# Last iteration of a recurrent stage: ScalarE and GpSimd take the second half of each chunk, SP issues the stores

## The chip, the cores and the metric

The program runs on one core of one Trainium2 chip. The metric is the device time of one execution in microseconds (us). Before the change the median of 3 runs is 2860.79 us (2860.59 to 2861.35).

## The reference, cut to what matters

The input `x` has 128 graphs of 128 tokens of 128 channels in f32, 16,384 tokens in all. Four blocks follow each other, each as `x = x + block(layernorm(x))`: a masked attention within each graph, a feed-forward with eight experts, a second masked attention, and the one that the change touches, a recurrent feed-forward of 30 steps:

```
def step(h, _):
    h = h + 0.01 * jnp.tanh(h)
    h = h * jax.nn.sigmoid(h)
    h = _layernorm(h, ln_w, ln_b)
    h = jnp.einsum('bsc,dc->bsd', h, W) + b
```

The result of the 30 steps is added to `x` and is the output, 8.39 MB in f32.

## The kernel before, in words

`recurrent_ffn` holds the whole state in SBUF. It cuts the 128 tiles of 128x128 into 16 chunks of 8 tiles (128x1024), and each chunk into two units, halves of 4 tiles (128x512). All engines walk the same two loops, iterations `i` and chunks `c`, each with its own program; semaphores set the order between them. There is no planner: the order on each engine is the order in which its `body(i)` writes it.

In an iteration, TensorE (PE) multiplies a unit with the weight (`product`) into a PSUM bank of `p_y`; ScalarE (ACT) takes the tanh, VectorE (DVE) mixes it in (`mix`), ScalarE takes the SiLU; TensorE transposes the unit into `p_gt`, and VectorE takes its statistics. The layer norm's factor `rstd` is found for four chunks at a time by nine small steps on 128x32 values (the Newton chain, `newton` on VectorE and `newton_square` on ScalarE), spread over the following chunks by `PLACES` and `ACT_PLACES`. In all but the last iteration the factor then goes to DRAM as a row, SP reads it back spread over all partitions into `rb`, and GpSimd (POOL) multiplies a chunk with it (line 1368). In its first 16 iterations GpSimd also adds the last bias to one chunk of `x_sb` (line 1375, counted by `s_xb`).

The last call, `body(ITERS)`, is different. The statistics of the last two chunks and the last two Newton chains are still to be done in its first chunks. TensorE computes `last_product` (line 1527): four tiles of 128x128 a unit, two matmuls a tile, so that tokens come to lie on partitions. `p_y` has banks for two chunks; `bank_taken` holds a unit's product until the same unit of the chunk two before has been read. VectorE's `add_x(o, u)` (line 1443) reads the bank, multiplies with `rstd` and adds `x_sb`, in four instructions of 128x128 a unit, and writes one of eight buffers of `out_sb`, 128x512 each; it waits until the store that used that buffer eight units before has landed. ScalarE's `store(o, u)` (line 1595) waits for the sum and issues one DMA of 256 KB to the output; in the program these stores stand behind ScalarE's Newton steps of the same chunk. After the last store ScalarE waits for all landings, and the program ends. GpSimd has nothing to do in this call, and SP's program has ended in waits for its own broadcasts.

Of the kernel before, what the change touches and what calls it, by code (L numbers as in the profile page):

```python
# [17 lines left out]
ALU = mybir.AluOpType  # L18
ACT = mybir.ActivationFunctionType
AX = mybir.AxisListType  # L20
P = 128
# [1200 lines left out]
def recurrent_ffn(nc, env, x_sb, xn_sb, out_dram, ln_w, ln_b, w_dram, b_dram, N_TILES=128, ITERS=30):  # L1222
# [6 lines left out]
    GC = 4  # L1229
# [15 lines left out]
    with ExitStack() as ctx:  # L1245
# [47 lines left out]
        s_rb = [sem(f"row_spread_{n}") for n in range(2 * GC)]  # L1293
        s_gs = sem("g_scaled")
        s_xb = sem("x_biased")
        s_sum = sem("result_summed")
        s_out = [sem(f"result_stored_{n}") for n in range(OUTS)]

        cols = lambda u: slice(u * UNIT, (u + 1) * UNIT)
# [2 lines left out]
        def units(s, u):  # L1302
            return s * UNITS + u + 1

        def wait(eng, s, value):
            if not isinstance(value, int) or value > 0:
                eng.wait_ge(s, value)  # L1307
# [23 lines left out]
        with nc.Block() as block:  # L1331
            @block.sync
            def _(sp):
                sp.dma_start(w_rows[:], w_dram).then_inc(s_load, 16)
                sp.dma_start(lnw_bc[:], ln_w.rearrange("(a c) -> a c", a=1).broadcast_to([P, P])).then_inc(s_load, 16)
                sp.dma_start(lnb_bc[:], ln_b.rearrange("(a c) -> a c", a=1).broadcast_to([P, P])).then_inc(s_load, 16)
                sp.dma_start(b_col[:], b_dram.rearrange("(c a) -> c a", a=1)).then_inc(s_load, 16)

                def body(i):
                    for q in range(GROUPS):  # L1340
                        k, par, use = GROUPS * i + q, q % 2, (GROUPS // 2) * i + q // 2
                        sp.wait_ge(s_row, k + 1)
                        for j in range(GC):
                            wait(sp, s_rb[par * GC + j], 16 * use)
                        sp.dma_start(row_dram[par], rstd_row[:, par, :]).then_inc(s_dw[par], 16)
                        sp.wait_ge(s_dw[par], 16 * use + 16)
                        for j in range(GC):
                            wait(sp, s_gs, GC * (k - 2) + j + 1)
                            row = row_dram[par:par + 1, j * CT:(j + 1) * CT, :].rearrange("a t c -> a (t c)")
                            sp.dma_start(rb[:, par * GC + j, :],  # L1350
                                         row.broadcast_to([P, CHUNK])).then_inc(s_rb[par * GC + j], 16)

                body(0)
                with sp.Fori(1, ITERS - 1) as i:
                    body(i)
                for par in range(2):
                    sp.wait_ge(s_dw[par], 16 * SPREADS // 2)
                    for j in range(GC):
                        sp.wait_ge(s_rb[par * GC + j], 16 * SPREADS // 2)

            @block.gpsimd
            def _(pool):
                def scale(i, c):

                    q, j = c // GC, c % GC
                    buf = (q % 2) * GC + j
                    pool.wait_ge(s_rb[buf], 16 * ((GROUPS // 2) * (i - 1) + q // 2 + 1))
                    nc.gpsimd.tensor_tensor(g[:, c, :], g[:, c, :], rb[:, buf, :], ALU.mult).then_inc(s_gs, 1)  # L1368

                pool.wait_ge(s_prep, PREP)  # L1370
                with pool.Fori(1, CHUNKS + 1) as i:
                    for c in range(CHUNKS):
                        scale(i, c)
                    x_chunk = x_sb[:, bass.ds((i - 1) * CT, CT), :]
                    nc.gpsimd.tensor_tensor(x_chunk, x_chunk,
                                            bias_bc[:].rearrange("p (a c) -> p a c", a=1).broadcast_to([P, CT, P]),
                                            ALU.add).then_inc(s_xb, 1)
                with pool.Fori(CHUNKS + 1, ITERS) as i:
                    for c in range(CHUNKS):
                        scale(i, c)  # L1380

            @block.vector
            def _(dve):
# [47 lines left out]
                    if n is not None and live_group(k):  # L1431
                        newton(k, q, n)

                def add_x(o, u):

                    n, q = o * UNITS + u, o // GC
                    dve.wait_ge(s_y, units(SLOTS + o, u))
                    dve.wait_ge(s_nw, CHAIN * (ALL_GROUPS - GROUPS + q + 1))
                    dve.wait_ge(s_xb, CHUNKS)
                    wait(dve, s_out[n % OUTS], 16 * (n // OUTS))  # L1440
                    for t in range(UT):
                        tile = u * UT + t
                        ins = nc.vector.scalar_tensor_tensor(  # L1443
                            out=out_sb[:, n % OUTS, t * P:(t + 1) * P], in0=p_y[:, o % 2, tile * P:(tile + 1) * P],
                            scalar=rstd[:, q, o % GC * CT + tile:o % GC * CT + tile + 1], in1=x_sb[:, o * CT + tile, :],
                            op0=ALU.mult, op1=ALU.add)
                    ins.then_inc(s_sum, 1)

                def body(i):
                    for c in range(CHUNKS):  # L1450
                        s = CHUNKS * i + c
                        if live(s - 1):
                            mix(s - 1, (c - 1) % 2, 1)
                        elif last(i):
                            add_x(c - 1, 1)
                        newton_part(i, c, 0)
                        if live(s - 2):
                            statistics(s - 2, (c - 2) % CHUNKS, 0)
                        newton_part(i, c, 1)
                        if live(s):  # L1460
                            mix(s, c % 2, 0)
                        else:
                            add_x(c, 0)
                        if live(s - 2):
                            statistics(s - 2, (c - 2) % CHUNKS, 1)
                        newton_part(i, c, 2)
                        if first(i) and 2 <= c < 2 + len(weight_steps):
                            weight_steps[c - 2]()
# [25 lines left out]
                weight_steps = [scale_weight, centre_weight, sum_bias, spread_bias, take_weight]  # L1494
                link(nc.vector.memset(centre[:], -5.0 / 3.0))
                iterations(dve, body)
                add_x(CHUNKS - 1, 1)

            @block.tensor
            def _(pe):  # L1500
# [6 lines left out]
                def bank_taken(s, u):  # L1507

                    if isinstance(s, int) and s - 2 >= SLOTS:
                        pe.wait_ge(s_sum, units(s - 2 - SLOTS, u))  # L1510
                    else:
                        wait(pe, s_u, units(s - 2, u))

# [53 lines left out]
            def _(act):  # L1567
# [20 lines left out]
                    if n is not None and live_group(k):  # L1588
                        newton_square(k, q, n)

                def store(o, u):
                    n = o * UNITS + u
                    act.wait_ge(s_sum, n + 1)
                    tile = o * CT + u * UT
                    act.dma_start(out_v[:, tile:tile + UT, :],
                                  out_sb[:, n % OUTS].rearrange("p (t c) -> p t c", t=UT)).then_inc(s_out[n % OUTS], 16)

                def body(i):
                    col = 0.0 if first(i) else bias[:]
                    if isinstance(i, int) and i == 1:  # L1600
                        act.wait_ge(s_prep, PREP)
                    for c in range(CHUNKS):
                        s = CHUNKS * i + c
                        if live(s):
                            tanh(s, c % 2, 0, col)
                        if live(s - 1):
                            silu(s - 1, (c - 1) % CHUNKS, 1, 0.0 if isinstance(i, int) and s - 1 < CHUNKS else bias[:])
                        k, q = GROUPS * i + (c - 10) // GC, (c - 10) // GC % GROUPS
                        if c % GC == 2 and spread_group(k):

                            use = (GROUPS // 2) * (i + (c - 10) // GC // GROUPS) + q // 2
                            act.wait_ge(s_rt, k + 1)
                            wait(act, s_dw[q % 2], 16 * use)
                            nc.scalar.copy(rstd_row[:, q % 2, :], p_rt).then_inc(s_row, 1)
                        newton_part(i, c, 0)
                        if live(s):
                            tanh(s, c % 2, 1, col)
                            silu(s, c, 0, col)
                        newton_part(i, c, 1)
                        if last(i) and c:  # L1620
                            store(c - 1, 0)
                            store(c - 1, 1)


                act.wait_ge(s_prep, 1)
                iterations(act, body)
                store(CHUNKS - 1, 0)
                store(CHUNKS - 1, 1)
                for n in range(OUTS):
                    act.wait_ge(s_out[n], 16 * CHUNKS * UNITS // OUTS)  # L1630


def make_constants(nc, ident, ident_bf, minus_half):
# [59 lines left out]
```

## Time and profile before

| what | value |
|---|---|
| median of the runs | 2860.79 us |
| the profiled execution's own time | 2858.99 us |
| its span, from the first to the last instruction | 2857.1 us |
| busy share of the span: PE, DVE, ACT, POOL | 95%, 88%, 74%, 61% |
| output stores: count, size of each | 32, 256 KB |

The busy shares are means over four blocks with different limits. The last iteration fills only about the last 40 us of the span, so it is read from views of that stretch. In the timeline a row gives the start, the time, the engine, the line, the operation, out<-in with shapes and the count; several instructions in a row on one engine are merged, and the brackets give the idle time before them and what ended it. ACTq and SPq are the queues' own instructions, DMA issues among them.

### The profile page before, as it was taken

The numbers are of one execution on the slowest core, as the hardware profiler recorded it, in microseconds if no ns is written. First come the engines' busy times: TensorE is split into PE (matmuls) and PEld (weight loads), VectorE is DVE, ScalarE is ACT, GpSimd is POOL, SyncE is SP. The second block draws the span as 40 slices with busy tenths as digits, with TensorE's granted clock in tenths as the row PEclk, the third lists the DMA queues.
The fourth block names the chain that finished last, engine by engine and source line by source line (L and its number), as shares of the span: only waits on it lengthen the run. The fifth ranks groups of instructions, "written<-read, shape, count | busy, mean of one in ns | idle before, by whom it ended". The sixth has DMA issues, their size and how long they took to land. (4 is left out here: it accounts for less than half of the span.)

```text
span 2857.1 us, 69846 instructions
## 1 busy us (share of the span) xinstructions
PE 2727.0 (95%) x20703; PEld 1796.3 (63%) x20703; DVE 2522.4 (88%) x6982; ACT 2125.5 (74%) x4032; POOL 1741.4 (61%) x1152
## 2 busy tenths in 40 slices
PE   6999959999999799999996999999999999999999
PEld 3666638888888466666665555555555555555556
DVE  4999968888888577777777999999999999999999
ACT  4777734444444566666665999999999999999994
POOL 2667653333332233333321999999999988888882
PEclk9999989999999899999998999999999999999999
DMA  5000000000000000000000555555555555555555
GB/s 151 23 26 22 22 16 1 0 0 0 0 0 1 27 16 15 15 15 15 16 8 27 188 204 203 191 199 205 192 196 207 192 193 206 197 192 203 204 188 171
DMA packets 132585, 281.78 MB, mean 99 GB/s; under 512 B 11760, under 2 KB 69152, under 8 KB 132512
## 3 DMA queue, kind: packets, MB, share of 16 engines
q1 hardware_dynamic: 115616, 272.44, 27.7%
q10 hardware_dynamic: 16896, 8.39, 1.0%
q8 instruction: 43, 0.70, 0.1%
q14 instruction: 30, 0.25, 0.0%
HBM read 270.49 MB, written 10.29 MB: 98 GB/s over the span
## 5 line engine op out<-in xcount | busy, mean ns | idle before, releaser
L1368 POOL TENSOR_TENSOR xn_sb<-xn_sb,d_rb 128x1024 f32<-128x1024 f32 x464 | 1084.2, 2372 | 153.3 <-DMA d_rb<-d_rstd_rows 153.1
L1521 PE MATMUL d_p_y<-xn_sb,d_w_main 128*128 128x512 f32 x1856 | 952.6, 595 | 0.0
L1535 PEld LDWEIGHTS d_p_gt<-ident,xn_sb 128*128 128x128 f32 x3840 | 438.9, 140 | 559.5 <-ACT xn_sb L1575 416.8
L1400 DVE BATCH_NORM_STATS2 d_stats<-d_p_gt 128x6 f32<-128x256 f32 x1920 | 718.6, 413 | 0.0
L1575 ACT ACTIVATE xn_sb<-d_th,d_bias 128x512 f32<-128x512 f32 x928 | 666.8, 719 | 11.7 <-DVE d_th L1393 0.9
L1393 DVE SCALAR_TENSOR_TENSOR d_th<-d_th,d_p_y 128x512 f32<-128x512 f32 x960 | 640.6, 667 | 4.1 <-ACT d_th L1571 3.9
L1571 ACT ACTIVATE d_th<-d_p_y,d_bias 128x512 f32<-128x512 f32 x928 | 625.5, 674 | 0.0
L1535 PE MATMUL d_p_gt<-ident,xn_sb 128*128 128x128 f32 x3840 | 583.7, 275 | 9.8 <-DVE d_stats L1400 8.6
L1103 DVE SCALAR_TENSOR_TENSOR x_sb<-m_p_y,m_combine,x_sb 128x128 f32 (+1 forms) x1024 | 311.4, 343 | 68.8 <-PE m_p_y L1145 52.2
L1192 ACT ACTIVATE m_hidden<-m_p_h,m_cols 128x512 f32<-128x512 f32 x256 | 176.5, 689 | 225.9 <-PE m_p_h L1137 225.9
L371 DVE TENSOR_REDUCE a_row_max<-a_p_s 128x4 f32<-128x512 f32 x384 | 238.1, 682 | 88.1 <-PE a_p_s L509 87.9
L237 POOL TENSOR_TENSOR a_rstd<-a_var,minus_half 128x4 f32<-128x4 f32 x64 | 65.9, 1030 | 383.6 <-DVE a_var L350 379.0
L1521 PEld LDWEIGHTS d_p_y<-xn_sb,d_w_main 128*128 128x128 f32 x1856 | 280.1, 191 | 6.2 <-issue 4.3
L1145 PEld LDWEIGHTS m_p_y<-m_w_sb,m_hidden 128*128 128x128 f32 x2048 | 266.3, 191 | 25.7 <-issue 3.8
L1145 PE MATMUL m_p_y<-m_w_sb,m_hidden 128*128 128x128 f32 x2048 | 271.1, 275 | 0.0
L733 ACT COPY a_prob_t<-a_p_w 128x512 f32<-128x512 f32 x224 | 132.7, 593 | 178.2 <-PE a_p_w L516 178.2
L738 ACT ACTIVATE a_prob<-a_p_s 128x512 f32<-128x512 f32 x384 | 201.4, 600 | 58.6 <-PE a_p_s L546 56.6
L388 DVE RECIPROCAL a_rden<-a_p_y 128x512 f32<-128x512 f32 x64 | 214.6, 3353 | 20.5 <-PE a_p_y L554 20.5
L995 POOL TENSOR_TENSOR m_ratio<-m_euler,m_gap 128x4 f32<-128x4 f32 x32 | 32.3, 1008 | 211.8 <-DVE m_gap L1055 211.8
L516 PE MATMUL a_p_w<-ident,a_prob 128*128 128x128 f32 x896 | 143.3, 282 | 1.4 <-ACT a_prob_t L733 1.2
L240 POOL TENSOR_SCALAR a_mask<-a_adj_in 128x512 bf16<-128x512 int32 x64 | 123.7, 1933 | 18.1 <-DMA a_adj_in<-in_adj_dram 9.2
L1135 PE MATMUL m_p_h<-m_xt_hi,m_w_lo 128*128 128x512 f32 x256 | 123.0, 480 | 0.0
(210 smaller groups left out, 3921.7 us busy)
## 6 DMA issues: line engine op xcount, KB each, us to landing
d_rb<-d_rstd_rows SPq DMA_DIRECT2D x464, 512.0 KB, 5.5
a_adj_in<-in_adj_dram SPq DMA_DIRECT2D x64, 256.0 KB, 2.9
out_dram<-d_out_sb ACTq DMA_DIRECT2D x32, 256.0 KB, 2.6
d_rstd_rows<-d_rstd_row SPq DMA_DIRECT2D x116, 16.0 KB, 1.4
m_w_sb<-in_L_ffn_w_dram SPq DMA_DIRECT2D x2, 512.0 KB
x_sb<-in_x_dram SPq DMA_DIRECT2D x1, 256.0 KB, 2.8
a_w_raw<-in_L_gnn_Wq_dram SPq DMA_DIRECT2D x2, 64.0 KB, 2.1
a_w_raw<-in_L_gnn_Wk_dram SPq DMA_DIRECT2D x2, 64.0 KB, 2.1
```

Source lines behind the costliest of these rows:

```text
L371: last = nc.vector.tensor_reduce(out=row_max[:, t], in_=p_s[:, t], axis=AX.X, op=ALU.max)
L388: nc.vector.reciprocal(rden[:], p_y[:]).then_inc(s_rden, 1)
L738: nc.scalar.activation(prob[:, t], p_s[:, t], ACT.Exp, scale=EXP_SCALE).then_inc(s_exp, 1)
L1103: last = nc.vector.scalar_tensor_tensor(out=x_tile, in0=p_y[:, e % 2, t, :], scalar=combine[:, par, t, e:e + 1], in1=x_tile, op0=ALU.mult, ...
L1145: last = nc.tensor.matmul(p_y[:, e % 2, t, :], hidden[:, e % 2, t * P:(t + 1) * P], w2_sb[:, e, :], start=True, stop=True)
L1368: nc.gpsimd.tensor_tensor(g[:, c, :], g[:, c, :], rb[:, buf, :], ALU.mult).then_inc(s_gs, 1)
L1393: nc.vector.scalar_tensor_tensor(out=th[:, b, cols(u)], in0=th[:, b, cols(u)], scalar=0.01, in1=p_y[:, b, cols(u)], op0=ALU.mult, op1=ALU. ...
L1400: ins = nc.vector.bn_stats(stats[:, q % 2, (j * CT + t) // 2].rearrange("p a s -> p (a s)"), p_gt[:, t * P:(t + 2) * P].rearrange("p (a c) ...
L1521: nc.tensor.matmul(p_y[:, c % 2, cols(u)], w_main[:], g[:, c, cols(u)], start=True, stop=True).then_inc(s_y, 1)
L1535: ins = nc.tensor.transpose(p_gt[:, t * P:(t + 1) * P], g[:, c, t * P:(t + 1) * P], ident[:])
L1571: nc.scalar.activation(th[:, b, cols(u)], p_y[:, b, cols(u)], ACT.Tanh, bias=col).then_inc(s_th, 1)
L1575: nc.scalar.activation(g[:, c, cols(u)], th[:, c % 2, cols(u)], ACT.Silu, bias=col).then_inc(s_g, 1)
```

## The change

In the last iteration the two halves of a chunk are treated differently. VectorE keeps `add_x` for the first half of each chunk only. For the second half, ScalarE reads the bank and multiplies with `rstd` into `out_sb` (`scale_result`, four activations `Copy` of 128x128 with the scale from a pointer), and GpSimd adds `x_sb` in place, one instruction of 128x512 a chunk, at the end of its program. SP issues all 32 stores, in the order of chunks and halves, and waits for their landings at the end; ScalarE issues none. TensorE's wait for a free bank is for VectorE in first halves and for ScalarE in second halves.

```
-        s_sum = sem("result_summed")
+        s_sum = sem("first_half_summed")
+        s_scaled = sem("second_half_scaled")
+        s_add = sem("second_half_summed")
...
             @block.sync
...
+                for o in range(CHUNKS):
+                    for u in range(UNITS):
+                        n, tile = o * UNITS + u, o * CT + u * UT
+                        sp.wait_ge(s_add if u else s_sum, o + 1)
+                        sp.dma_start(out_v[:, tile:tile + UT, :],
+                                     out_sb[:, n % OUTS].rearrange("p (t c) -> p t c", t=UT)).then_inc(s_out[n % OUTS], 16)
+                for n in range(OUTS):
+                    sp.wait_ge(s_out[n], 16 * CHUNKS * UNITS // OUTS)
...
             @block.gpsimd
...
+                pool.wait_ge(s_xb, CHUNKS)
+                for o in range(CHUNKS):
+                    n = o * UNITS + 1
+                    half = out_sb[:, n % OUTS].rearrange("p (t c) -> p t c", t=UT)
+                    pool.wait_ge(s_scaled, o + 1)
+                    nc.gpsimd.tensor_tensor(half, half, x_sb[:, o * CT + UT:(o + 1) * CT, :], ALU.add).then_inc(s_add, 1)
...
             @block.vector
...
-                        elif last(i):
-                            add_x(c - 1, 1)
...
-                            add_x(c, 0)
+                            add_x(c)
...
-                add_x(CHUNKS - 1, 1)
...
             @block.tensor
...
-                        pe.wait_ge(s_sum, units(s - 2 - SLOTS, u))
+                        pe.wait_ge(s_scaled if u else s_sum, s - 2 - SLOTS + 1)
...
             @block.scalar
...
-                def store(o, u):
...
+                def scale_result(o):
+
+                    u, n, q = 1, o * UNITS + 1, o // GC
+                    act.wait_ge(s_y, units(SLOTS + o, u))
+                    act.wait_ge(s_nw, CHAIN * (ALL_GROUPS - GROUPS + q + 1))
+                    wait(act, s_out[n % OUTS], 16 * (n // OUTS))
+                    for t in range(UT):
+                        tile = u * UT + t
+                        ins = nc.scalar.activation(out_sb[:, n % OUTS, t * P:(t + 1) * P], p_y[:, o % 2, tile * P:(tile + 1) * P],
+                                                   ACT.Copy, scale=rstd[:, q, o % GC * CT + tile:o % GC * CT + tile + 1])
+                    ins.then_inc(s_scaled, 1)
...
-                        if last(i) and c:
-                            store(c - 1, 0)
-                            store(c - 1, 1)
+                        if last(i):
+                            scale_result(c)
...
-                store(CHUNKS - 1, 0)
-                store(CHUNKS - 1, 1)
-                for n in range(OUTS):
-                    act.wait_ge(s_out[n], 16 * CHUNKS * UNITS // OUTS)
```

## Rows read from the trace of the kernel before

**Rows 1.** Windows: stretch, length, busy us of each engine, clock, DMA share, GB/s.
```profile
core 0: us, PE busy (x) PEld busy (x) DVE busy (x) ACT busy (x) POOL busy (x), PEclk, DMA share, GB/s
2831.00:2836.00 5.00, 5.00 (x40) 4.48 (x38) 5.00 (x21) 0.00 (x0) 0.00 (x0) 1.00 0.98 276
2836.00:2841.00 5.00, 5.00 (x41) 4.67 (x40) 5.00 (x21) 0.00 (x0) 0.00 (x0) 1.00 0.79 218
2841.00:2846.00 5.00, 5.00 (x40) 4.68 (x40) 5.00 (x21) 0.00 (x0) 0.00 (x0) 1.00 1.02 288
2846.00:2851.00 5.00, 5.00 (x41) 4.73 (x40) 5.00 (x20) 0.00 (x0) 0.00 (x0) 1.00 0.92 259
```
**Rows 2.** The chain of waits from 2816 us to the end, by line.
```profile
by line: DVE d_out_sb L1443 67.0%; issue 9.0%; DVE d_stats L1400 7.1%; DVE d_th L1393 2.8%; DVEq L1307 2.6%; DVE d_rstd L1423 0.9%; DVE d_p_nw L1418 0.7%; DVE d_rstd L1420 0.7%; DVEq L1331 0.6%; DVE d_p_nw L1410 0.3%; DVE d_rstd L1416 0.1%
```
**Rows 3.** Timeline of the last iteration, the rows of the argument.
```profile
2818.24 0.21 ACT L1582 ACTIVATE d_y<-d_rstd 128x32 f32<-128x32 f32 x1
...
2819.93 1.14 DVE L1443 SCALAR_TENSOR_TENSOR d_out_sb<-d_p_y,d_rstd,x_sb 128x128 f32<-128x128 f32 x4
...
2820.55 1.95 PE L1527 MATMUL d_p_y<-d_w_main,xn_sb 128*128 128x128 f32 x16
...
2822.75 0.77 DVE L1400 BATCH_NORM_STATS2 d_stats<-d_p_gt 128x6 f32<-128x256 f32 x2
...
2823.42 1.13 DVE L1443 SCALAR_TENSOR_TENSOR d_out_sb<-d_p_y,d_rstd,x_sb 128x128 f32<-128x128 f32 x4
2824.45 0.21 DVE L1410 TENSOR_SCALAR d_p_nw<-d_stats 128x32 f32<-128x32 f32 x1
...
2824.70 0.19 DVE L1416 TENSOR_SCALAR d_rstd<-d_p_nw 128x32 int32<-128x32 int32 x1
...
2824.92 0.23 ACT L1582 ACTIVATE d_y<-d_rstd 128x32 f32<-128x32 f32 x1 [6.47 <-DVE d_rstd L1416]
...
2825.98 25.32 PE L1527 MATMUL d_p_y<-d_w_main,xn_sb 128*128 128x128 f32 x192 [0.22 <-DVE d_out_sb L1443]
...
2831.40 22.82 DVE L1443 SCALAR_TENSOR_TENSOR d_out_sb<-d_p_y,d_rstd,x_sb 128x128 f32<-128x128 f32 x88
```
**Rows 4.** Groups by line and shape, whole span: count, busy us, mean ns, idle before.
```profile
L1368 POOL TENSOR_TENSOR xn_sb<-xn_sb,d_rb 128x1024 f32<-128x1024 f32 x464 | 1084.2, 2372 | 153.3 <-DMA d_rb<-d_rstd_rows 153.1
...
L285 POOL TENSOR_TENSOR a_proj_n<-a_proj_n,a_beta 128x512 f32<-128x512 f32 x32 | 40.8, 1274 | 2.5
...
L1375 POOL TENSOR_TENSOR x_sb<-x_sb,d_bias_bc 128x1024 f32 x16 | 38.0, 2372 | 0.0
L1015 POOL TENSOR_TENSOR x_sb<-x_sb,m_xn 128x512 f32 x28 | 35.9, 1281 | 58.1 <-DVE m_xn L1088 58.1
L250 POOL TENSOR_TENSOR a_centred_r<-x_sb,a_stats_r 128x512 f32<-128x512 f32 x32 | 33.5, 1048 | 0.0
...
L1571 ACT ACTIVATE d_th<-d_p_y,d_bias 128x512 f32<-128x512 f32 x928 | 625.5, 674 | 0.0
...
L1571 ACT ACTIVATE d_th<-d_p_y 128x512 f32<-128x512 f32 x32 | 18.7, 584 | 16.4 <-PE d_p_y L1516 16.4
...
L773 ACT ACTIVATE a_xn<-x_sb,a_offset,a_rstd 128x128 f32<-128x128 f32 x32 | 13.1, 482 | 0.0
...
L1527 PE MATMUL d_p_y<-d_w_main,xn_sb 128*128 128x128 f32 x256 | 33.8, 285 | 1.2 <-DVE d_out_sb L1443 1.2
```
**Rows 5.** The tile `d_out_sb`: its store issues (ns min/median/max, first and last start), and landings.
```profile
L1595 ACTq DMA_DIRECT2D out_dram<-d_out_sb x32: 378/379/1097, 2819.3 to 2854.2; - x32
...
DMA to landing us min/median/max: 2.3/2.6/4.3
```
**Rows 6.** Timeline of ScalarE in the first block: three of line 773.
```profile
104.85 1.25 ACT L773 ACTIVATE a_xn<-x_sb,a_offset,a_rstd 128x128 f32 x3
```
**Rows 7.** Waits of SP's queue from 2800 us to the end.
```profile
SPq L1331 <- PEq L1331: 55.6, 1, 55.6
```
**Rows 8.** DMA queues from 2836 to 2838 us: packets, MB, share.
```profile
q8 instruction: 1, 0.02, 5.2%
```

More of the change, by code:

```diff
@@ L1432, in newton_part, with add_x @@
                         newton(k, q, n)
-                def add_x(o, u):
-                    n, q = o * UNITS + u, o // GC
+                def add_x(o):
+                    u, n, q = 0, o * UNITS, o // GC
                     dve.wait_ge(s_y, units(SLOTS + o, u))
@@ L1589, in newton_part @@
                         newton_square(k, q, n)
-                def store(o, u):
[L1592 to L1596, printed above, removed]
+                def scale_result(o):
[8 more added lines that the diff above has]
+                    ins.then_inc(s_scaled, 1)
                 def body(i):
```

## The prediction

> **What bounds the kernel now.** I read the windows of the last 40 us first, because the edit touches nothing before them. In every window from 2831 us on VectorE (DVE) is busy for the whole stretch, ScalarE (ACT) and GpSimd (POOL) do nothing, and the DMA engines move 218 to 288 GB/s at a share of 0.79 to 1.02 [rows 1]. The reader is to see two things there: one engine is full while two stand idle, and the store stream is not far behind. The chain of waits confirms the first: from 2816 us on, 67% of it is line 1443, the `add_x` of VectorE [rows 2]. The timeline gives the pace. The last 88 of the 128 instructions of line 1443 take 22.82 us, so one starts every (22.82 - 0.34)/87 = 0.258 us and a half chunk of four every 1.03 us [rows 3]. Thirty-two half chunks at that pace are 33 us, and TensorE follows them: its last 192 matmuls take 25.32 us, 0.131 us each, while 16 that had no wait took 1.95 us, (1.95 - 0.285)/15 = 0.111 us each, 0.285 being one alone [rows 3, 4]. So one half chunk costs TensorE 8 x 0.111 = 0.89 us when nobody holds it up, 1.78 us a chunk, against VectorE's 2.07.
>
> The last store is issued at 2854.2; with the least landing time, 2.3 us [rows 5], it has landed at 2856.6, and the span ends 0.5 us later, at 2857.1.
>
> **VectorE's half.** The change takes 64 of the 128 instructions off VectorE: 16 half chunks of 1.03 us, 16.5 us. VectorE then needs 1.03 us of every 1.78 us that TensorE takes, so it no longer sets the pace, and the gain is what the next limit allows.
>
> **ScalarE's half.** It gets 64 scalings of 128x128 out of PSUM with a pointer for the scale. No row has this form. The nearest is line 773, the same size with two pointers: 482 ns each, and three in 1.25 us, so a pitch of (1.25 - 0.482)/2 = 0.384 us [rows 4, 6]. A tanh of 128x512 with a pointer bias takes 674 ns and without one 584 [rows 4], so a pointer is worth 0.09. I take 0.294 us pitch and 392 ns for the last, 3 x 0.294 + 0.392 = 1.27 us a half chunk; the ends are 0.9 (a straight line between 128x32 at 0.21 and 128x512 at 0.674 gives 0.305 for the last, and I let the others follow at 0.2) and 3 x 0.384 + 0.482 = 1.63. All are below 1.78, so ScalarE doesn't pace the stage either; it adds its time once, behind the last product. The 32 store issues leave this engine, and it no longer holds stores back while it waits for VectorE's Newton step, as in the 6.47 us idle ahead of 2824.92 [rows 3].
>
> **GpSimd's half.** It adds 16 pieces of 128x512 f32 in SBUF. The same operation took 1274 ns (line 285) and 1281 ns (line 1015) [rows 4]; I take 1.28. It is idle here, so this too costs only once, at the end, as long as it stays under 1.78. Bounds: 1.05 us would be the quickest two-input row of this size (line 250) and 2.37 the 128x1024 add of line 1375 [rows 4].
>
> **The queues.** SP did nothing in the last 55.6 us but wait for the end [rows 7], so its queue holds the 32 stores alone. An issue took 0.38 us on ScalarE's queue [rows 5]; two a chunk are 0.76 of 1.78, so issuing doesn't pace SP. In order it waits for VectorE's half, then GpSimd's half of a chunk. So the first half of chunk o+1 can't leave before GpSimd is done with chunk o: stores leave in pairs. The final wait for all landings moves from ScalarE to SP at no cost. GpSimd's wait for its own bias adds was met long before. TensorE's wait for a free bank now names ScalarE for second halves; a bank has two chunks, 3.56 us of TensorE work, against 1.27 of ScalarE, so it stays hidden.
>
> **Sum by TensorE.** Its two unwaited products from 2820.55 are those of chunk 2. From there 28 half chunks: 2820.55 + 27 x 0.89 + 1.06 = 2845.6. Then ScalarE 1.3, GpSimd 1.28: last store issued at 2848.2, landing 2.3, end 0.5: 2851.0, that is 6.1 us less.
>
> **Sum by the store stream.** 32 stores of 256 KB: at the 288 GB/s of the one window with a share above 1 [rows 1], 262,144 bytes take 0.91 us, or 1.82 a chunk, against TensorE's 1.78. So the stores are the slower of the two, and what matters is when they start to run without a gap. VectorE's order decides that. `add_x` of (0, second) at 2819.93 and of (1, second) go, 1.03 us each, so the Newton start at 2824.45 moves up by 2.06 to 2822.4; it needs the statistics of 2822.75, now 2821.7, done 0.77 later: 2822.5 [rows 3]. Its second step follows 0.25 later and takes 0.19; ScalarE's square, 0.23, is done at 2823.2. Behind it stands the scaling of chunk 2: 2824.5, GpSimd 2825.8. That store lands at 2828.1. It is the 6th; from there each is ready before the one ahead is through, so 26 more follow at 0.91: 2851.8, with the end 2852.3.
>
> One more cost: instruction fetches use the same engines. One of them took 5.2% of 16 engines over 2 us, 1.66 us of one engine [rows 8], and the 5 us around it moved 218 GB/s, the least of all from 2831 on [rows 1]. Before, the stream had slack to make this up; now it has none. A store is through only when its slowest engine is. I take 0.5 us, between 0 (the fetch falls on a gap) and 1.66. So 2852.8 against 2857.1: 4.3 us less.
>
> The profiled execution took 2858.99 us, 1.9 more than its span, and the median of the runs is 2860.79. I subtract from the median: 2856.5.
>
> **Rivals.**
> *TensorE sets the end* (chance 0.18). If the stores run quicker than 288 GB/s, the first sum holds: 2860.79 - 6.1 = 2854.7. For it: the stream's short windows vary, and TensorE and stores lie within 2% of each other. Against: the share of 1.02 says that all 16 engines were taken at 288 [rows 1]. The Trainium skill (DMA: Bandwidth & Descriptors, section Specifications) gives some 358 GB/s as a core's limit to HBM; by that a store would take 0.73 us and this rival would hold, but no window of this stage comes near it.
>
> *ScalarE paces* (0.12). If its short instructions don't overlap at all, a half chunk costs 4 x 0.482 = 1.93 us, more than 1.78. Sixteen from 2818.45, when ScalarE is free [rows 3], end at 2849.3; with GpSimd and the store 2853.4, 3.7 less: 2857.1. Against: line 773 did overlap [rows 6].
>
> *GpSimd is slowed and paces* (0.08), the other side. The first scaling is done at 2819.7; sixteen adds of p each and 2.8 us behind the last end at 2822.5 + 16p, which passes 2857.1 from p = 2.16. At 2.37 us the span is 2860.4, 3.3 more: 2864.1. From p = 2.52 it would be over 0.2%. For it: VectorE, ScalarE and the stores all work in SBUF beside it, which it has not had in this mix. Against: lines 285 and 1015 kept 1.27 to 1.28 [rows 4], and line 1368, beside VectorE, ScalarE and the broadcasts, took no more per element (2372/1024 = 2.3 ns) than they (2.5). The Trainium skill (GPSIMD Engine Reference, section Engine selection) speaks against the change: it puts elementwise work on VectorE and calls GpSimd about twice as slow for two inputs. Twice 1.03 is 2.06, and by that the end would be 2855.5, an estimate: only 1.6 less. The rows at 1.28 say otherwise.
>
> **How the numbers follow.** The store stream has 0.62. Its own range is 2855 to 2858: faster stores at one end, two fetches in the way at the other. With 0.18 at 2854.7, 0.12 at 2857.1 and 0.08 from 2859 up to 2866, the range is 2854.2 to 2859.8. A measurement of this kernel can tell about 0.2%, 5.7 us, from no change: under 2855.1 is faster. The TensorE case and the lower edge of the stream's lie there, 0.18 + 0.06 = 0.24. Slower by as much needs GpSimd at over 2.5 us, or a stream at two thirds of its pace: 0.06. Between: 0.70.
>
> **What would show it.** In the windows after 2830 us VectorE should fall to some 60% busy, ScalarE to 70%, GpSimd to 70%, with the DMA share near 1.0 throughout at 285 to 292 GB/s. Time from issue to landing should grow from a median of 2.6 to 3 us and more. If it stays at 2.3 to 2.6, the stream isn't the bound. The scalings should take 0.35 to 0.48 us, the adds 1.28. TensorE's pitch should be 0.111 with next to no wait for a bank, its last matmul at about 2845.6. GpSimd adds of over 1.8 us, a table load on ScalarE ahead of the first scaling, or a time above 2858 would make the prediction wrong.

## The result, and the profile after

The changed kernel takes 2856.34 us (median of 20 runs, 2853.84 to 2857.57), against 2860.44 us (2857.93 to 2861.86) for the kernel before in as many runs. The ratio is 0.9985 with a 95% interval of 0.9978 to 0.9992, so by the ratio it is faster by 4.3 us, with 2.3 to 6.3 as the interval; the two medians are 4.1 apart. The forecast was 2856.5, 4.3 us less than the 2860.79 of its own three runs. That it comes within 0.2 us is luck: the interval alone reaches 2 us to either side.

The profiled execution has a span of 2854.0 us, only 3.1 less than before. The other 1.2 us lie ahead of the last iteration, which began that much later in this execution: in the ten profiles of this study the last iteration begins anywhere between 2813.6 and 2818.2 us. So I count a **tail**, from the first weight load (LDWEIGHTS) of the last product to the end of the span. First the kernel before, then the one after, in the timeline (start, time, engine, line, operation):

```profile
2814.77 0.41 PEld L1527 LDWEIGHTS d_p_y<-d_w_main,xn_sb 128*128 128x128 f32 x3
```
```profile
2816.00 0.30 PEld L1540 LDWEIGHTS d_p_y<-d_w_main,xn_sb 128*128 128x128 f32 x2
```

The tail was 2857.1 - 2814.77 = 42.3 us and is 2854.0 - 2816.00 = 38.0 us: 4.3 us less, within the part of the program that was changed.

The windows of the changed kernel (stretch, length, busy us of each engine with counts, clock, DMA share, GB/s):

```profile
2825.00:2830.00 5.00, 4.96 (x44) 4.77 (x43) 4.28 (x18) 3.79 (x16) 3.67 (x3) 1.00 0.90 253
2831.00:2836.00 5.00, 5.00 (x47) 5.00 (x46) 3.02 (x12) 3.45 (x12) 3.47 (x3) 1.00 1.03 290
2836.00:2841.00 5.00, 5.00 (x47) 5.00 (x47) 3.06 (x12) 3.15 (x12) 3.81 (x3) 1.00 0.94 265
2841.00:2846.00 5.00, 5.00 (x48) 5.00 (x47) 3.38 (x12) 3.09 (x12) 3.59 (x3) 1.00 1.01 286
2846.00:2851.00 5.00, 1.26 (x12) 1.07 (x10) 1.13 (x4) 1.80 (x7) 2.74 (x3) 1.00 1.02 288
```

Beside [rows 1] VectorE has gone from full to 3.02 to 3.38 of 5 us, and ScalarE and GpSimd are busy for 62 to 76%. In three of the four windows from 2831 us on the DMA engines stand at a share of 1 and 286 to 290 GB/s, even in the last, where TensorE is done after 1.26 us. The window of 2836 to 2841 has 0.94 and 265; there the prediction, which wanted 285 to 292 throughout, missed. What waits for what has turned round:

```profile
L1540 PE MATMUL d_p_y<-d_w_main,xn_sb 128*128 128x128 f32 x256 | 29.7, 275 | 0.0
...
L1396 POOL TENSOR_TENSOR d_out_sb<-d_out_sb,x_sb 128x512 f32<-128x512 f32 x16 | 20.3, 1269 | 21.8 <-ACT d_out_sb L1612 21.7
L1459 DVE SCALAR_TENSOR_TENSOR d_out_sb<-d_p_y,d_rstd,x_sb 128x128 f32<-128x128 f32 x64 | 18.3, 361 | 7.0 <-PE d_p_y L1540 6.9
L1612 ACT ACTIVATE d_out_sb<-d_p_y,d_rstd 128x128 f32<-128x128 f32 x64 | 18.3, 370 | 8.1 <-PE d_p_y L1540 8.1
```

In these groups by line (count, busy us, mean ns, idle before and its releaser) VectorE and ScalarE now wait for TensorE, and TensorE's multiplications (MATMUL) for nobody; one weight load waits 0.2 us for VectorE. Before, TensorE waited for line 1443 [rows 4]. The chain of waits follows the same engines, TensorE 67.7% where VectorE had 67.0% [rows 2]:

```profile
by line: PE d_p_y L1540 67.7%; PE d_p_gt L1548 6.2%; POOLq L1333 3.2%; POOL d_out_sb L1396 3.2%; ACT d_out_sb L1612 2.9%; PE d_p_y L1534 2.2%; issue 1.9%
```

That chain is a trap for the reader: its last pieces are GpSimd's, which is done with its last add at 2849.8, and the 4 us from there to the end don't appear in it, because a store's time in a DMA queue is no instruction. The stores themselves show it (issue time ns min/median/max, first and last start; then landing):

```profile
L1366 SPq DMA_DIRECT2D out_dram<-d_out_sb x32: 372/592/1790, 2820.6 to 2849.8; - x32
...
DMA to landing us min/median/max: 2.3/3.6/4.8
```

Against [rows 5] the median landing has gone from 2.6 to 3.6 us, and an issue, which took 0.38 us when the queue was free, takes 0.592 in the median. The last one lasted 0.89, close to the 0.91 us in which a store drains.

### The profile page after: what moved, and what is told of

It reads as the page before. It is cut to its first block and busy times, and to the rows that moved or that the text cites. A ratio compares the mean times of both kernels' runs of the same rounds, so it can differ in the third digit from the quotient of the medians.

```text
span 2854.0 us, 69721 instructions
## 1 busy us (share of the span) xinstructions
PE 2713.7 (95%) x20574; PEld 1797.4 (63%) x20703; DVE 2508.5 (88%) x6918; ACT 2147.8 (75%) x4096; POOL 1761.5 (62%) x1168
## 5 line engine op out<-in xcount | busy, mean ns | idle before, releaser
L1416 DVE BATCH_NORM_STATS2 d_stats<-d_p_gt 128x6 f32<-128x256 f32 x1920 | 963.6, 669 | 0.0
L1409 DVE SCALAR_TENSOR_TENSOR d_th<-d_th,d_p_y 128x512 f32<-128x512 f32 x960 | 886.5, 923 | 4.1 <-ACT d_th L1584 3.9
```

Source lines behind the costliest of these rows:

```text
L1409: nc.vector.scalar_tensor_tensor(out=th[:, b, cols(u)], in0=th[:, b, cols(u)], scalar=0.01, in1=p_y[:, b, cols(u)], op0=ALU.mult, op1=ALU. ...
L1416: ins = nc.vector.bn_stats(stats[:, q % 2, (j * CT + t) // 2].rearrange("p a s -> p (a s)"), p_gt[:, t * P:(t + 2) * P].rearrange("p (a c) ...
```

## The experiments

All tails are counted as above (the expectations say first matmul, which starts 0.1 us behind the first weight load); times are medians, and the kernel before, run beside them, had 2860.59 us.

| run | last iteration begins | span | tail | time |
|---|---|---|---|---|
| before | 2814.77 | 2857.1 | 42.3 | 2860.4 to 2860.6 |
| after | 2816.00 | 2854.0 | 38.0 | 2856.34 |
| wide_rows | 2813.58 | 2849.9 | 36.3 | 2854.27 |
| half_bytes | 2817.64 | 2853.7 | 36.1 | 2854.79 |
| pool_twice | 2817.85 | 2864.7 | 46.8 | 2865.95 |
| vector_adds | 2817.09 | 2856.6 | 39.5 | 2858.49 |
| sp_only | 2817.42 | 2859.7 | 42.3 | 2861.01 |
| act_stores | 2814.64 | 2852.6 | 38.0 | 2857.27 |
| late_newton | 2818.22 | 2855.5 | 37.3 | 2856.51 |
| adds_first | 2816.87 | 2855.0 | 38.1 | 2857.32 |

A single kernel's time has an interval of 2 to 3 us to either side here, so differences under that are read from the tails, which are one profile each. How far the tail of one kernel moves from profile to profile was not measured; the pairs that should agree do so within 0.1 us (before and sp_only, after and act_stores).

**Is it the stores? Larger pieces (wide_rows).**

```
-        sp.dma_start(out_v[:, tile:tile + UT, :],
-                     out_sb[:, n % OUTS].rearrange("p (t c) -> p t c", t=UT)) ...
+        sp.dma_start(out_rows[:, n, :], out_sb[:, n % OUTS]) ...
```

with `out_rows = out_dram.rearrange("(o g) (q t) c -> (g q) o (t c)", g=UT, t=UT)`.

> The changed kernel, but each store writes its 128x512 to 128 rows of 2 KB in the output instead of 512 rows of 512 B; the same 8.39 MB, to other places. The tail is counted from the first matmul of the last product to the end of the span: 42.3 us before, 38.0 after. Theory 'store stream': the stream at 0.91 us a store sets the end because of its 512 B pieces. With 2 KB pieces a store takes under 0.89 us, landing times fall back to about 2.3 us, and the end follows the last GpSimd add: tail 36.5 us, time 2855 us. Rival 'rate is not of the piece': the DMA engines stay at 290 GB/s whatever the piece, tail 38.0, time 2856.3. Rival 'TensorE sets the end already': no difference, and landing times as in the changed kernel.

The tail is 36.3 us, 1.7 less than after, with every engine's work unchanged. Ratio to before 0.9981 (0.9971 to 0.9990).

```profile
2834.00:2839.00 5.00, 5.00 (x48) 5.00 (x47) 3.02 (x12) 3.42 (x12) 3.45 (x4) 1.00 0.85 320
2839.00:2844.00 5.00, 5.00 (x47) 5.00 (x46) 3.02 (x12) 3.18 (x12) 3.77 (x3) 1.00 0.79 296
```
```profile
L1367 SPq DMA_DIRECT2D out_dram<-d_out_sb x32: 332/384/656, 2818.2 to 2847.4; - x32
DMA to landing us min/median/max: 2.0/2.3/3.8
```

In the windows the engines move 296 to 320 GB/s at a share of 0.79 to 0.85, where the changed kernel moved 286 to 290 at 1; landing is back at 2.3 us, and issues at 0.384. So the rate of 290 GB/s belonged to the way the stores were cut: 16 engines at 290 GB/s are one piece of 512 B per engine every 28 ns. The edit changes the order of addresses along with the length of the pieces, and no run separates the two. With the stream out of the way the end is set by TensorE and what follows its last product: scaling, add, one landing, 0.5 us. The Trainium skill (DMA: Bandwidth & Descriptors, section Specifications) puts the least transfer for line rate at 512 B. The run differs: 512 B pieces held the stores to 290 GB/s, and 2 KB pieces, in their other order, moved more at a lower share.

**Half the bytes (half_bytes).**

```
-        sp.dma_start(out_v[:, tile:tile + UT, :], ...)
+        sp.dma_start(out_v[:, tile:tile + UT // 2, :],
+                     out_sb[:, n % OUTS, 0:UNIT // 2].rearrange("p (t c) -> p t c", t=UT // 2)) ...
```

> The changed kernel, but each of the 32 stores writes only the first half of its tiles, 128 KB, in the same 512 B pieces; half of the output is left out. Theory 'store stream': the DMA share falls to about 0.5, each store lands some 1.9 us after its issue, and the end follows the last GpSimd add: tail 36.2 us against 38.0. Rival 'TensorE, ScalarE and GpSimd set the end already': only the last landing gets shorter, by some 0.45 us, tail 37.5.

36.1 us, and the stream at half load:

```profile
2833.00:2838.00 5.00, 5.00 (x47) 5.00 (x46) 3.02 (x12) 3.28 (x12) 3.46 (x4) 1.00 0.51 144
```

Both ways of unloading the stream end at the same place, near the TensorE sum of the prediction, 36.2 us into the tail. That it is so near is partly luck: the last store is issued at 33.8 us where the sum has 33.4, and it lands in 2.0 and 1.8 us instead of 2.3. So the store stream costs the changed kernel 1.7 to 1.9 us over what TensorE, ScalarE and GpSimd need.

**How much room GpSimd has (pool_twice).**

```
...
+                    nc.gpsimd.tensor_tensor(spare[...], half, x_sb[...], ALU.add).then_inc(s_spare, 1)
                     nc.gpsimd.tensor_tensor(half, half, x_sb[...], ALU.add).then_inc(s_add, 1)
```

> The changed kernel with every GpSimd add done twice (once into a spare tile), so that a half chunk costs GpSimd 2.54 us. Theory 'GpSimd has room up to the pace of TensorE, and decides from 2.16 us on': now GpSimd sets the pace, sixteen times 2.54 from 4.9 us into the tail, store and end 2.8: tail 48.3 us, 6 us over before, time 2866.5. Rival 'GpSimd slows the others through SBUF': the single adds get longer than 1.27 us and the tail is longer still, over 50 us. Rival 'GpSimd is off the path': tail 38 to 40.

46.8 us and 2865.95: slower than before, ratio 1.0019 (1.0009 to 1.0029). GpSimd, which after its first add waits for nobody in this run, decides the stage at 2.45 us a half chunk, about twice its price, and then the change is a loss. Where between 1.27 and 2.45 that begins was not measured; the prediction's 2.16 stays an estimate. The expected 48.3 was 1.5 too high, because adds without a gap start closer together than they last:

```profile
2833.73 1.29 POOL L1401 TENSOR_TENSOR d_out_sb<-d_out_sb,x_sb 128x512 f32<-128x512 f32 x1
2834.96 1.28 POOL L1400 TENSOR_TENSOR d_spare<-d_out_sb,x_sb 128x512 f32<-128x512 f32 x1
2836.18 1.29 POOL L1401 TENSOR_TENSOR d_out_sb<-d_out_sb,x_sb 128x512 f32<-128x512 f32 x1
```

The pitch is 1.22 us at a recorded 1.28. Work of VectorE, ScalarE and the stores beside it didn't lengthen the adds.

**The adds on VectorE (vector_adds).**

```
+                            add_x(c)
+                            if c:
+                                add_second(c - 1)
...
```

`add_second` is VectorE's `tensor_tensor` of 128x512 behind the wait for `s_scaled`; GpSimd's loop is gone.

> The changed kernel, but VectorE adds x to the scaled second halves (one 128x512 add a chunk, behind the next chunk's first half) and GpSimd does nothing. Theory 'store stream': VectorE has room (1.03 + 0.65 of 1.78 us a chunk), the add itself gets shorter than 1.27 us, and the end stays with the stores: tail 37.7 to 38.5 us. Theory of the rule that elementwise work belongs on VectorE: the shorter add shows in the end, tail 37.3 or less. Rival 'VectorE becomes the pace again': tail over 39.

The add got shorter, 683 ns against 1269, and the end came later: 39.5 us (ratio to before 0.9991, 0.9982 to 1.0001). My 37.7 to 38.5 missed, and so did the rule; the last rival has the number, but not by the pace. From 2840 to 2845 us TensorE is full, VectorE has 0.7 of 5 us free and the stream runs at its limit; it is from 2826 to 2831 us that VectorE is nearly full, TensorE short of work and the stream at 215 GB/s (windows):

```profile
2826.00:2831.00 5.00, 4.13 (x37) 3.94 (x36) 4.72 (x18) 3.69 (x15) 0.00 (x0) 1.00 0.74 215
2840.00:2845.00 5.00, 5.00 (x47) 5.00 (x46) 4.32 (x15) 3.13 (x12) 0.00 (x0) 1.00 1.01 288
```

The timeline puts it down to VectorE's order in the first chunks: the add of a chunk now stands behind the first half of the next one. The add of chunk 1 so comes behind the first half of chunk 2, and that behind the first steps of the Newton chain; the fourth store leaves 10.95 us into the tail, against 8.0 in the changed kernel. No run put the adds in another place on VectorE.

```profile
ACT d_y L1598 <- DVE d_rstd L1426: 2.6, 1, 2.6
ACT d_out_sb L1615 <- DMA out_dram<-d_out_sb: 2.1, 3, 1.4
PEld d_p_y L1543 <- DVE d_out_sb L1453: 1.1, 1, 1.1
```

In these waits (us in total, times, longest) ScalarE waits 2.6 us for the Newton step, 2.0 after the change, and TensorE loses 1.1 us on a bank once. The sixth store, with which the gapless run begins in the changed kernel, leaves at 2829.78, 12.7 us into the tail, against 2826.99, 11.0, in the changed kernel; 1.7 us later, and the end is 1.5 later. The Trainium skill (GPSIMD Engine Reference, section Engine selection) puts such adds on VectorE, GpSimd being about twice as slow; the time per add agrees (1269 against 683 ns), but GpSimd waits 0.5 us a chunk for ScalarE in the changed kernel, so its speed isn't what the stage needs.

**SP alone (sp_only): the kernel before, with the stores on SP.**

```
-                        if last(i) and c:
-                            store(c - 1, 0)
-                            store(c - 1, 1)
+                        sp.wait_ge(s_sum, n + 1)
+                        sp.dma_start(out_v[:, tile:tile + UT, :], ...)
...
```

> The kernel before with one part of the change: SP issues all stores and waits for them; VectorE still adds both halves of every chunk, ScalarE and GpSimd get nothing. Theory: VectorE's 0.258 us an instruction sets the end, so the early stores leave sooner but the last one doesn't: tail (first matmul of the last product to the end) 42.0 to 42.4 us against 42.3 before, time within 0.5 us of before. Rival 'the stores held up on ScalarE's queue cost time': tail 41.5 or less.

42.3 us, and a ratio of 0.9999 (0.9990 to 1.0009): nothing, as expected. The third to the seventh store leave sooner, the last one doesn't, since VectorE's line is still 68.6% of the chain.

**The split alone (act_stores): the changed kernel, with the stores on ScalarE.**

```
                             scale_result(c)
+                            if c:
+                                store(c - 1, 0)
+                                store(c - 1, 1)
...
```

> The changed kernel with the stores left on ScalarE, two issues behind each scaling, for the chunk before. Theory: an issue costs ScalarE 0.38 us and more when the queue is full (0.84 to 0.89 us each on SP at the end of the changed kernel), so ScalarE needs 1.04 + 2 x 0.4 or more and the waits between, about 1.95 us a chunk, and becomes the pace: tail 39 to 40.5 us against 38.0. Rival 'the issuing queue does not matter': 38.0. Rival 'backpressure of the stream holds ScalarE fully': over 42.

38.0 us, as in the changed kernel (ratio to before 0.9987, 0.9978 to 0.9997): the rival held, and my expectation of 39 to 40.5 missed. The timeline of ScalarE and its queue shows why:

```profile
2829.86 0.37 ACT L1610 ACTIVATE d_out_sb<-d_p_y,d_rstd 128x128 f32<-128x128 f32 x1 [0.64 <-PE d_p_y L1532]
2829.86 0.38 ACTq L1599 DMA_DIRECT2D out_dram<-d_out_sb  x1
2830.12 0.62 ACT L1610 ACTIVATE d_out_sb<-d_p_y,d_rstd 128x128 f32<-128x128 f32 x2
2830.60 0.41 ACTq L1599 DMA_DIRECT2D out_dram<-d_out_sb  x1
2830.62 0.38 ACT L1610 ACTIVATE d_out_sb<-d_p_y,d_rstd 128x128 f32<-128x128 f32 x1
```

An issue runs beside an activation, so it isn't added to it, and ScalarE still idles 0.64 us a chunk waiting for TensorE. The two parts together settle it, to the 0.1 us of the tails: all of the gain is the split of the halves, none of it the move to SP. The Trainium skill (Trainium Kernel Development and Optimization, section Key Constraints) says that DMAs of all issuing queues run on the same 16 engines and another queue saves only issue time; these two runs agree, at 0 us.

**An earlier start of the stream (late_newton).** In the changed kernel the second half of chunk 2 waits on ScalarE for a Newton step of the last group, which nobody needs before chunk 12:

```profile
2824.35 0.23 ACT L1595 ACTIVATE d_y<-d_rstd 128x32 f32<-128x32 f32 x1 [1.99 <-DVE d_rstd L1432]
2824.49 1.13 ACT L1612 ACTIVATE d_out_sb<-d_p_y,d_rstd 128x128 f32<-128x128 f32 x4
```

The edit, on VectorE and ScalarE alike:

```
                 def newton_part(i, c, place):
+                    if last(i) and c >= 2:
+                        c -= GC
+                        if c < 2:
+                            return
```

> The changed kernel with the last group's Newton chain, needed only from chunk 12 on, four chunks later (chunks 6 to 9 instead of 2 to 5 of the last iteration, on VectorE and ScalarE). Theory 'the stream's gapless run begins with the second half of chunk 2, which waits 2.0 us on ScalarE for a Newton step': that half is ready 0.7 us earlier and the end moves with it: tail 37.3 us against 38.0. Rival 'the end hangs on later stores or on fetches': 38.0.

37.3 us. The sixth store leaves 10.3 us into the tail instead of 11.0, and the end moves by as much. The time, 2856.51 at 0.9982 (0.9973 to 0.9991), can't tell 0.7 us from the changed kernel; as far as the tail goes it is the better version, 1.0 us above the 36.3 without the stream's limit. Its stores land 0.9 us apart from the second one on (9.1 us into the tail), so the stream now runs without a gap nearly from its start. The sixth issue marks the start of that run in the changed kernel; in vector_adds it is the fourth store, landing at 13.3 us.

**Adds before statistics (adds_first).**

```
...
                         newton_part(i, c, 0)
+                        if last(i):
+                            add_x(c)
                         if live(s - 2):
                             statistics(s - 2, (c - 2) % CHUNKS, 0)
...
-                        else:
-                            add_x(c)
```

> As the one with the late Newton chain, and in the last iteration VectorE does the first half of chunks 0 and 1 before the statistics that stood ahead of it. Theory: the first stores leave 0.7 to 1.0 us earlier, so that the stream's early gaps shrink; tail 36.8 to 37.2 us against 38.0. Rival 'TensorE loses it again, as its transposes wait for the statistics': tail 37.3 to 38, with new idle of TensorE ahead of the transposes of 0.6 us.

38.1 us (ratio to before 0.9986, 0.9977 to 0.9995): the rival held, just above its 37.3 to 38. TensorE's transposes wait for the statistics that were put back, and the scaling of chunk 1 waits for TensorE:

```profile
2821.52 0.63 PE L1552 MATMUL d_p_gt<-ident,xn_sb 128*128 128x128 f32 x4 [0.80 <-DVE d_stats L1416]
...
2823.08 1.14 ACT L1620 ACTIVATE d_out_sb<-d_p_y,d_rstd 128x128 f32<-128x128 f32 x4 [1.51 <-PE d_p_y L1544]
```

The first store left 0.7 us earlier, the sixth at 2827.82, 10.95 us into the tail, no sooner than in the changed kernel. One early store bought nothing here.

Taken together, the tail minus the time of the sixth issue is 27.0 us in the changed kernel, 27.0 in act_stores and late_newton, 27.1 in adds_first and 26.8 in vector_adds. The prediction's stream sum from that store on was 2.3 + 26 x 0.91 + 0.5 + 0.5 = 27.0: least landing, 26 stores, the fetch and the end.

## Why the prediction held, point by point

- **VectorE stops being the bound.** Shown: its share fell to 60 to 68%, TensorE waits for it only once, 0.2 us.
- **ScalarE 1.27 us a half chunk.** Measured: 370 ns each, four in 1.15 us, so a pitch of (1.15 - 0.37)/3 = 0.26 where I took 0.294; the term was 0.12 us too long. It idles ahead of most chunks, so the rival "ScalarE paces" is out.
- **GpSimd 1.28 us.** Measured 1.269. "GpSimd is slowed" is out for the changed kernel; pool_twice shows that it would decide the stage at 2.45.
- **TensorE.** Its last product was to end at 2845.6, 30.8 us into the tail; in wide_rows, half_bytes and the changed kernel it ends at 31.3. The step missed by 0.4 us. 0.3 of that comes with the one wait for VectorE's first half of chunk 2, for which I had no term: in late_newton, where TensorE doesn't wait for it, the product ends at 31.0. In the changed kernel it hides behind the stores.
- **The store stream.** The sixth store was to leave at 2825.8, 11.0 us into the tail; it leaves at 11.0. On the way two small misses cancel: ScalarE's square was done at 8.6 us instead of 8.4, and the scaling behind it was shorter than I took it. The sixth store lands at 13.3 and the last at 37.5, both as forecast. That the stream sets the end is shown by wide_rows and half_bytes, which take its limit away and leave 36.1 to 36.3, and by late_newton, where the end moves with its start.
- **The 0.5 us for instruction fetches.** The size is roughly right. In the window of 2836 to 2841 the stream made 265 GB/s where 290 was its rate, 5 x (1 - 265/290) = 0.4 us, and one store issue took 1.79 us there:

```profile
2836.01 1.79 SPq L1366 DMA_DIRECT2D out_dram<-d_out_sb  x1
```

One fetch falls between 2830 and 2852 us. That it is the cause of the dip is argued from coincidence, though from ten: in each of the ten profiles a fetch of 16 KB starts 18.5 to 23.2 us into the tail, and the longest gap between two landings behind the sixth store, 2.0 to 3.0 us, begins within 0.9 us of it. No run took a fetch away. What such a gap costs in the end varies. Behind it stores land 0.75 us apart for a while and win most of it back; about 0.3 us stays in the changed kernel, about nothing in act_stores and vector_adds.
- **"It no longer holds stores back."** The prediction listed this beside ScalarE's half without a price. It is worth nothing: with SP's issues alone (sp_only) the end doesn't move, and without them (act_stores) the gain is whole.

The likeliest case came, and the change lies inside 0.2%; one result says little about whether the chances were well chosen.

## What to carry to other kernels

When a full engine is relieved, ask what the next one to be full needs, down to the transfers: here 4.3 us of the 16.5 taken off VectorE came through. TensorE's pace would have let 6.0 through (42.3 - 36.3), and the stores, at 0.91 us each, took 1.7 of these. For a stream that is about to be the bound, the sum is its first gapless transfer plus the count times its rate; in late_newton the end moved by the 0.7 us by which that run began sooner, while neither a shorter add (vector_adds) nor another issuing queue (act_stores) brought it forward. And a chain of waits that stops at the last instruction with microseconds left points at a queue, which is read from issue times and landings.

## What was not expected of the hardware

- A DMA issue on ScalarE's queue runs beside an activation: both start at 2829.86 in act_stores, and a chunk of four scalings and two issues took no longer than one without issues.
- Adds of GpSimd without a gap start every 1.22 us while each is recorded at 1.28.
- VectorE's recorded durations vary between executions without any change of pace. The same mix of 128x512 (line 1393 before, 1409 after) has a mean of 667 ns before and 923 ns after, and from 705 to 761 in the other eight profiles:

```profile
L1393 DVE SCALAR_TENSOR_TENSOR d_th<-d_th,d_p_y 128x512 f32<-128x512 f32 x960 | 640.6, 667 | 4.1 <-ACT d_th L1571 3.9
```
```profile
L1409 DVE SCALAR_TENSOR_TENSOR d_th<-d_th,d_p_y 128x512 f32<-128x512 f32 x960 | 886.5, 923 | 4.1 <-ACT d_th L1584 3.9
```

The recurrent stage took as long in both: from the first weight load of its first product, at 1576.69 and 1577.42 us, to that of the last product it is 1238.1 and 1238.6 us. So a duration of VectorE compared between two profiles says little here; starts of successive instructions say more.
